# Rows of the stacks of queries and keys interleaved over 96 partitions

## The edit

The destination of the stack transfers takes every third partition, beginning at the number of the part, in place of 32 neighbouring ones. Sources, sizes, order and waits stay as they are, and q_stack and k_stack get the same order of rows. The other two rows, 96 and 97, stay where they are.

```diff
@@ load_stack (SyncE)
-                        sp.dma_start(stack[n * HD:(n + 1) * HD, g * J:(g + 1) * J, :].bitcast(f32),
+                        sp.dma_start(stack[n:KS:3, g * J:(g + 1) * J, :].bitcast(f32),
                                      part[:, which, :].bitcast(f32)).then_inc(done, 16)
@@ load_third (ScalarE's queue, first batch only)
-                    act.dma_start((q_stack, k_stack)[which][parity(b)][2 * HD:3 * HD, g * J:(g + 1) * J, :].bitcast(f32),
+                    act.dma_start((q_stack, k_stack)[which][parity(b)][2:KS:3, g * J:(g + 1) * J, :].bitcast(f32),
                                   part[:, which, :].bitcast(f32)).then_inc((q_loaded, k_loaded)[which][parity(b)][g], 16)
```

## The program it belongs to

```python
deg = adj.sum(axis=1)
norm_adj = adj * deg_inv_sqrt[:, None] * deg_inv_sqrt[None, :]
x = _layernorm(x + einsum('nm,bmo->bno', norm_adj, einsum('bni,io->bno', x, weight)) + bias)
q, k, v = (x @ w_qkv) split into 8 heads of 32
attn = softmax(where(adj == 0, -inf, (q @ k.T) * 32 ** -0.5))
o = (attn @ v) @ w_proj + b_proj
x = _layernorm(x + o + (layernorm(o) * ln_gamma + ln_beta))
```

## Where the time went without the edit

| | |
|---|---|
| median of 3 runs | 948.19 us (948.03 to 949.5) |
| profiled execution, its own time | 947.77 us |
| its span | 946.0 us |
| TensorE matmul (PE) busy | 866.4 us, 92% |
| VectorE (DVE) busy | 777.4 us, 82% |
| ScalarE (ACT) busy | 756.1 us, 80% |
| GpSimd (POOL) busy | 133.4 us, 14% |
| DMA queue q1 | 48816 packets, 70.08 MB, 48.2% of 16 engines |

### One profiled run, no edit

The page is one execution under the profiler, slowest core; times in us unless marked ns, Lnnn a source line. Parts: engine busy times, 40 slices in busy tenths (PEclk is TensorE's granted clock), DMA queues, the critical chain, the costliest instruction groups (busy, mean ns, idle before and its releaser), DMA issues. The chain is left out here.

```text
span 946.0 us, 15588 instructions
## 1 busy us (share of the span) xinstructions
PE 866.4 (92%) x4684; PEld 556.8 (59%) x4684; DVE 777.4 (82%) x2384; ACT 756.1 (80%) x1875; POOL 133.4 (14%) x114
## 2 busy tenths in 40 slices
PE   5766999999999999999999999999999999979893
PEld 4654656666575666656575666657565665646341
DVE  6675777888889898888989888888989889786865
ACT  4155898888888888888889898888888888888971
POOL 4101010111112021111102011111102111111111
PEclk9987999999999999999999999999999999999997
DMA  5458445273656536274555627265653627355001
GB/s 158 60 72 115 68 67 80 45 104 58 79 90 85 95 52 102 40 105 76 79 91 76 102 43 107 46 90 91 79 91 59 103 43 89 58 69 90 2 24 45
DMA packets 49187, 71.59 MB, mean 76 GB/s; under 512 B 5328, under 2 KB 23760, under 8 KB 49104
## 3 DMA queue, kind: packets, MB, share of 16 engines
q1 hardware_dynamic: 48816, 70.08, 48.2%
q10 hardware_dynamic: 288, 0.52, 0.5%
HBM read 11.27 MB, written 8.39 MB: 21 GB/s over the span
## 5 line engine op out<-in xcount | busy, mean ns | idle before, releaser
L603 ACT ACTIVATE neg_s<-neg_s,neg_max 128x512 f32<-128x512 f32 x512 | 369.8, 724 | 84.2 <-DVE neg_max L801 82.4
L801 DVE CUSTOM_DVE_ANT_0 neg_s<-ps,negmask 128x512 f32<-128x512 f32 x512 | 332.7, 685 | 59.0 <-issue 32.7
L595 ACT ACTIVATE pt<-ps 128x512 f32<-128x512 f32 x512 | 275.1, 593 | 18.0 <-PE ps L482 17.8
L482 PE MATMUL ps<-q_stack,k_stack 98*128 98x512 f32 x512 | 269.1, 583 | 8.6 <-DMA q_stack<-c_rows 8.4
L478 PE MATMUL ps<-negmask_t,ident_b 128*128 128x512 bf16 x512 | 200.2, 391 | 9.0 <-ACT pt L595 9.0
L458 PE MATMUL ps<-k_stack,q_stack 96*128 96x512 f32 x512 | 177.2, 416 | 24.8 <-DVE c_rows L791 10.7
L458 PEld LDWEIGHTS ps<-k_stack,q_stack 96*128 96x128 f32 x512 | 98.6, 193 | 65.5 <-DVE neg_max L801 20.4
L495 PE MATMUL ps<-pt,v 128*32 128x512 f32 x1024 | 124.0, 602 | 0.0
L478 PEld LDWEIGHTS ps<-negmask_t,ident_b 128*128 128x128 bf16 x512 | 49.5, 97 | 125.6 <-issue 72.1
L482 PEld LDWEIGHTS ps<-q_stack,k_stack 98*128 98x128 f32 x512 | 102.9, 201 | 12.6 <-issue 11.9
L603 ACT ACTIVATION_READ_ACCUMULATOR neg_s<-neg_s,neg_max 128x1 f32 x512 | 101.2, 198 | 0.0
(11 more groups left out here) (102 smaller groups left out, 1416.1 us busy)
## 6 DMA issues: line engine op xcount, KB each, us to landing
k_stack<-stage_hi SPq DMA_DIRECT2D x64, 256.0 KB, 7.5
q_stack<-stage_hi SPq DMA_DIRECT2D x63, 256.0 KB, 5.3
q_stack<-stage_lo SPq DMA_DIRECT2D x32, 256.0 KB, 5.6
x_raw<-in_x SPq DMA_DIRECT2D x31, 256.0 KB, 3.6
k_stack<-stage_lo SPq DMA_DIRECT2D x31, 256.0 KB, 9.7
out<-o SPq DMA_DIRECT2D x15, 512.0 KB, 6.0
pt<-in_adj SPq DMA_DIRECT2D x2, 512.0 KB, 4.3
q_stack<-c_rows SPq DMA_DIRECT2D x64, 8.0 KB, 2.7
```

The costliest lines, as they stand in the source:

```text
L482: nc.tensor.matmul(ps[:, bank, :], k_stack[parity(b)][0:KC, h, m * P:(m + 1) * P], q_stack[parity(b)][0:KC, h, :], start=False, stop=True) ...
L595: nc.scalar.activation(pt[:, (b * UNITS + u) % PT_RING, n, :], ps[:, st_bank(u, n)[0], :], ACT.Exp).then_inc(p_exp, 1)
L603: nc.scalar.activation(neg_s[:, (b * TILES + k) % MS_RING, :], neg_s[:, (b * TILES + k) % MS_RING, :], ACT.Exp, bias=neg_max[:, parity(b), ...
L801: nc.vector.tensor_tensor_reduce(out=neg_s[:, (b * TILES + k) % MS_RING, :], in0=ps[:, SA + (k if k < 4 else k + 1 if k < 20 else k + 2) % ...
```

## Measured

Change in run time: -2.3%.

The changed kernel takes 927.23 us, the median of 5 runs (926.86 to 928.99); beside it the kernel before took 949.5 us (948.03 to 952.67). The ratio is 0.9766 (0.9743 to 0.9789): 22.2 us less. The profiled execution after has a span of 925.4 us, against 946.0.

What follows compares the result with a forecast made beforehand. The prediction took TensorE to set the pace mid-run; 2 to 3 us off the fill's wait for keys and perhaps 1 us behind c, booked as 3 us off 948.2, gave 945.2 us, between 941.8 and 949.2 us.

Steps and rivals of the forecast that it cites:

- TensorE sets the pace in the middle, transfers are on the path in two places: Whole run: TensorE busy 51.01 of 52 us mid-run; waits only 4.1 us for first keys, 8.4 us for c.
- Perhaps 1 of the 8.4 us behind c: TensorE's seven waits for the two small rows of c, 8.4 us together: perhaps 1 us comes off.
- 2 to 3 of the 4.1 us in the fill: Pipeline fill: of TensorE's 4.1 us wait for the first stack of keys, 2 to 3 us come off.
- An earlier start may bring the clock up slightly, I book nothing: From 52 to 103 us, granted clock 0.78: earlier scores may raise it no more than slightly; nothing booked.
- A stack transfer needs 7.5 to 9.7 us, the landing shortens by 2 to 3 us: Stack transfers of 256 KB, median 7.5 to 9.7 us: spreading over 96 partitions shortens the landing by 2 to 3 us.
- few ways into the memory: Stack landings: writers to 32 neighbouring partitions crowd on few ways; a step of three spreads them over 96 partitions.
- The sum: Whole kernel: 948.2 - 3 gives 945.2 us.
- The two terms: Savings claimed: 2 to 3 of 4.1 us in the fill, perhaps 1 of 8.4 us behind c.
- Writes with a step could be the slower ones, 955 us: Stack landings: 9.7 us grows by half, fill waits 4 us more, c some 3 us; chance of slower 0.11.

## Looking back

### Why the prediction was wrong: the direction and the cause held, the path and the sizes did not

It gave 945.2 us, 941.8 to 949.2, and a chance of 0.48 for faster; the kernel takes 927.23 us (949.5 before, ratio 0.9766).

**The main cause.** A stack transfer into 32 neighbouring partitions is slow because of where it lands. With every third of 96 partitions the transfers of keys take half the time (3.9 for 7.5 us, 4.9 for 9.7 us at the median), so waits of TensorE behind transfers go, once in the fill and then again and again. With nothing else running, six such transfers take 14.2 us into neighbours and 8.9 us with the step of three. It isn't the step: with every second partition of 0 to 63 the six take 14.0 us, and the kernel with that layout takes 947.07 us against 948.41. The Trainium skill, page "SBUF — State Buffer", section "Door 1: The DMA port swizzle", says that transfers get their rate from the number of ports that their partitions reach, and that 0 to 63 reach no more than 0 to 31; the 14.0 against 14.2 us agree.

**"TensorE sets the pace in the middle, transfers are on the path in two places."** This is the step that failed; the two sizes below follow from it. The transfers were on the path in a third place of the fill, behind the late x, and in most batches of the middle. TensorE was busy 51.01 of 52 us there, and after the change it is busy 50.75 of 52; that share didn't show what was to be had. The distance between two issues of the rows of c shows it (two small rows per transfer, which the transposed scores need; 32 issues in all, two per batch). From the 4th issue to the 28th every second distance is 26.2 us each time after the change, while before it wandered from 26.2 to 27.4 us. That makes 4.75 us; from the 2nd to the 30th it is 7.1 us. With batches 2 to 15 alone changed the kernel took 941.04 us against 949.9, by the ratio 9.4 us less (6.3 to 12.6), and its stretch from the 4th to the 28th issue fell to that of the changed kernel (641.40 and 641.44 us, for 646.19 before). So the layout of these batches holds the time; through which waits is known in part only. The list names 2.2 us of waits for the rows of c between 170 and 800 us, in four entries of up to 1.0 us, and no entry names the rest.

**"Perhaps 1 of the 8.4 us behind c."** This term failed by its size. The wait list had named seven waits, 3.9 us of them in one, and all of them went. The reason given, that most of these transfers end long before they are read, was not true of the waits in the list: each entry is a transfer that did come last. The rows of c are 8 KB each, but they stood behind the stacks, 256 KB each, in the same queue, and landed in 2.7 us at the median, 1.8 after.

**"2 to 3 of the 4.1 us in the fill."** This is the term that failed by most. Up to the first weighing matmul (the first product of the attention weights with v) 15.1 us came off, 111.2 to 96.1 us; two other kernels with slow transfers in batches 0 and 1 had it at 109.3 and 109.4 us, so 13 to 15 us is what the change is worth there. With batches 0 and 1 alone changed the kernel took 936.82 us against 948.41. The prediction booked only the wait with a stack's name on it. Three late transfers stood in a row: the first stack of keys (TensorE idle 4.1 us, until 52.67 us); x, issued at 65.19 us and used at 72.78 us, for which VectorE waited 2.5 us, and TensorE 3.5 us behind VectorE in an entry that names VectorE; and the rows of c, issued at 85.25 us, for which TensorE waited 3.9 us until 93.16 us. After the change x is in use 4.6 us after its issue, and TensorE waits neither for the stack nor for c. The three waits add up to 11.5 us. Some of the one behind VectorE stays: such waits total 3.9 us in the fill after the change, for 6.7 before, so the entries fall by 10.8 us in all.

**"An earlier start may bring the clock up slightly, I book nothing."** Wrong in the clock itself, and open in what it is worth. From 52 to 103 us it went from 0.78 to 0.93. The clock was at 0.50, the lower of its two levels, from 72 to 80 and from 92 to 96 us, during and after the idle stretches before it. With the old layout and short rows of unused matmuls in the three waits, the granted clock from 52 to 112 us was 0.91, as in the changed kernel; the first weighing matmul came at 107.0 us, 2.3 to 4.2 us earlier than with that layout alone (109.3 to 111.2 us) and 10.9 us later than in the changed kernel. So about 2 to 4 of the 15 us hung on the clock; yet that kernel took 947.79 us against 948.58, a ratio of 1.0001 (0.9987 to 1.0016). The clock follows the waits here and is not the main cause.

**"A stack transfer needs 7.5 to 9.7 us, the landing shortens by 2 to 3 us."** Right in direction, and the reason given, few ways into the memory, held as far as it went: a wider spread that stays in partitions 0 to 63 opened none. The two figures were those of the keys alone; the transfers of queries, half of all, took 5.3 and 5.6 us. The keys gained more than estimated, 3.6 and 4.8 us, the queries less, 1.6 and 2.0 us.

**The sum.** The two terms gave 3 to 4 us, of which the forecast took 3. Measured in the profiles, the fill gave 15.1 us and the stretch from the 2nd to the 30th issue 7.1 us, while 1.6 us were lost at the end.

**"Writes with a step could be the slower ones, 955 us."** Nothing of it showed: no layout with a step was slower than the neighbours (14.0, 8.9, 5.8 and 10.3 us against 14.2 us for six transfers).

### What to carry to other kernels

Ask of a transfer inside the core which partitions it writes, and not only how many: six transfers of 32 rows each took 14.2 us as neighbours, 14.0 us spread over 0 to 63, 8.9 us spread over 0 to 95 and 5.8 us over 0 to 127. When the order of rows is free, as along a contraction, spread the rows of each single transfer over both sides of partition 64; that several transfers together cover both sides didn't help, as the six to neighbours also wrote 0 to 95. When pricing shorter transfers, follow every transfer that shares the queues, small ones and those whose lateness a compute engine passes on, and read the time per batch from distances between equal events: with TensorE busy for 98% of a window, 4.75 us were lost between the 4th and the 28th issue of the rows of c, and the list of waits named 2.2 us of them.

### What was not expected of the hardware

- Sixteen transfer engines were fully busy in both layouts (share 1.0 and more of a 4 us window), at 125 to 167 GB/s before and up to 252 GB/s after: the same busy share stood beside either rate.
- The layout of the stacks slows other transfers too: the output's transfer, not touched, landed in 3.4 us in place of 6.0 us.
- After a stretch of 4 us in which TensorE was busy 2.35 us, its granted clock was 0.57 for the next 4 us, and 13 matmuls ran there, against 31 in the 4 us that followed.
